# Edges sorted into source buckets on chip, then counted by one matmul per chunk and round into a PSUM bank named by a register

## What was changed

The edges are first sorted into eight buckets of 64 sources, on chip: VectorE finds each edge's bucket, TensorE counts the edges ahead of it (a triangular matmul), and 68 matmuls of one-hot rows move the edges' fields (destination, type, low bits of the source) to their places in 75 chunks, each of which belongs to one bucket. The counting then takes three rounds over the 75 chunks. In a round each chunk needs one matmul: 128 rows (64 sources times two types) by 512 destinations, added into the PSUM bank of its bucket, whose number TensorE loads from SBUF into a register, eight at a time. The destination rows are made once and kept. ScalarE reads five banks and VectorE three between rounds. The halves go to DRAM, and the total and the last type's counts are formed by reading them back. The third round's banks are read at the start of `graph_layers`, where the masks are now made too, between the first products. The diff, cut to its core:

```diff
...
+BUCKETS = 8
+CHUNKS = CH + BUCKETS - 1
+CW = CHUNKS + 1
+ROUTE_PIECES = 4
+KEY_PIECES = 5
+SMALL_BYTES = 8640
+KEY_PIECE = CHUNKS // KEY_PIECES
+ACT_BANKS = 5
...
+def grid(step):
+    return step * ROUND
...
+        def store_half(queue, slot, matrix, h, signal):
+
+            for q in range(2):
+                queue.dma_start(counts[slot, 64 * q:64 * (q + 1)], matrix[64 * h:64 * (h + 1), q:BUCKETS:2]).then_inc(signal, 16)
...
+            acc, w_raw, _ = split_early(early)
+            sp.wait_ge(wt_turned, 6)
+            sp.dma_start(acc, x).then_inc(res_in, 16)
+            sp.wait_ge(wt_turned, WT_GROUPS)
+            sp.wait_ge(wk_done, 1)
+            for p in range(3):
+                sp.dma_start(w_raw[:, p], weights[0, p]).then_inc(raw_in[p], 16)
+            sp.wait_ge(act_read, ACT_BANKS)
+            sp.wait_ge(dve_read, BUCKETS - ACT_BANKS)
+            store_half(sp, SLOT3, tally[0], 0, first_stored)
+            store_half(sp, SLOT3 + 1, tally[0], 1, first_stored)
+            sp.wait_ge(first_stored, 64)
+            sp.dma_start(total[:], counts[SLOT3]).then_inc(parts_in, 16)
+            sp.dma_start(part_count[:], counts[SLOT3 + 1]).then_inc(parts_in, 16)
...
-            for group in range(last):
-                pair, g = divmod(group, per_pair)
-                slot = group % 2
-                pool.wait_ge(rounded, group + 1)
-                if g == 0:
-                    if pair == 2:
-                        pool.wait_ge(total_done, 1)
-                    nc.gpsimd.tensor_tensor(sum_a[:, pair % 2], packed[:, slot], sum_b[:, pair % 2],
-                                            ALU.subtract).then_inc(unpacked, 1)
-                else:
-                    nc.gpsimd.tensor_tensor(packed[:, slot], packed[:, slot], whole[:, slot], ALU.subtract).then_inc(summed, 1)
...
-            for group, (_, end) in enumerate(spans):
-                act.wait_ge(hot_used, end)
-                if group >= 2:
-                    act.wait_ge(unpacked, group - 1)
-                for m in range(NB):
-                    copy(packed[:, group % 2, m], ps[:, group % 2, m], bias=SHIFT).then_inc(tile_read, 1)
...
+            for i in range(2):
+                act.wait_ge(counted, i + 1)
+                for b in range(ACT_BANKS):
+                    copy(tally[i][:, b], ps[:, b]).then_inc(act_read, 1)
...
+            nc.vector.tensor_tensor(in_bucket[:], bucket_up[:].unsqueeze(1).to_broadcast([P, BUCKETS, CH]),
+                                    bucket_f[:].unsqueeze(2).to_broadcast([P, BUCKETS, CH]), ALU.is_equal).then_inc(bucket_ready, 1)
...
-            def one_hot(pair, c, slot):
-                if pair == 0:
-                    nc.vector.tensor_scalar(src_hot[:, bass.ds(c, 1)], node_f[:], edge_f[:, 0, bass.ds(c, 1)], None, ALU.is_equal)
-                nc.vector.tensor_scalar(dst_hot[:, bass.ds(slot, 1)], node_f[:], edge_f[:, 1, bass.ds(c, 1)],
-                                        weight[:, pair, bass.ds(c, 1)], ALU.is_equal, ALU.mult).then_inc(hot_ready, 1)
...
-                nc.vector.tensor_scalar(has_edge[:, m], total[:, m], 1.0, None, ALU.min).then_inc(has_ready, 1)
-            nc.vector.tensor_reduce(most[:], total[:], mybir.AxisListType.XY, ALU.max).then_inc(most_ready, 1)
...
+            dve.wait_ge(prefix_done, 1)
+            step(nc.vector.tensor_scalar(bases[:, 0, 4:], totals, grid(128.0), -grid(128.0), ALU.add, ALU.add))
+            for i in range(3):
+                shift = 1 << i
+                step(nc.vector.tensor_tensor(bases[:, i + 1, 4:], bases[:, i, 4:], bases[:, i, 4 - shift:4 + BUCKETS - shift], ALU.add))
+            for k in range(BUCKETS):
+                ins = nc.vector.scalar_tensor_tensor(place_parts[:, k], prefix[:, k // 4, k % 4], bases[:, 3, 3 + k:4 + k],
+                                                     in_bucket[:, k], ALU.add, ALU.mult)
...
+            def hot(out, row, pairs, columns, width, op=ALU.is_equal):
+                return nc.vector.tensor_tensor(out.rearrange("p c (s w) -> p c s w", w=2), row_pairs(row, columns, width),
+                                               column_pairs(pairs, columns, width), op)
+
+            wide_piece = CH // ROUTE_PIECES
+            for i in range(ROUTE_PIECES):
+                part = slice(i * wide_piece, (i + 1) * wide_piece)
+                later(hot(slot_hot[:, part], neg_node[:, 0:P], slot_of[:, part], wide_piece, P))
+                step(hot(chunk_hot[:, part], pos[:, 0:CW], chunk_of[:, part], wide_piece, CW))
+                chunks = chunk_hot[:, part].rearrange("p c (s w) -> p c s w", w=2)
+                for a, field in enumerate((dst_field, src_field)):
+                    ins = nc.vector.tensor_tensor(fields_hot[:, part, a].rearrange("p c (s w) -> p c s w", w=2), chunks,
+                                                  column_pairs(field[:, part], wide_piece, CW), ALU.mult)
+                ins.then_inc(route_ready, 1)
...
+            def first_hot(i):
+                part = slice(i * KEY_PIECE, (i + 1) * KEY_PIECE)
+                hot(key_first[:, part], pos[:, 0:P], key_pair3[:, part], KEY_PIECE, P).then_inc(first_keys, 1)
+
+            def second_hot(i):
+                part = slice(i * KEY_PIECE, (i + 1) * KEY_PIECE)
+                hot(key_second[:, part, 0:64], pos[:, P:192], key_pair3[:, part], KEY_PIECE, 64)
+                hot(key_second[:, part, 64:P], pos[:, 0:64], key_pair4[:, part], KEY_PIECE, 64).then_inc(second_keys, 1)
+
+            def third_hot(i):
+                part = slice(i * KEY_PIECE, (i + 1) * KEY_PIECE)
+                hot(key_first[:, part], pos[:, 64:192], key_pair4[:, part], KEY_PIECE, P).then_inc(third_keys, 1)
+
+            def read_banks(i):
+                dve.wait_ge(counted, i + 1)
+                for b in range(ACT_BANKS, BUCKETS):
+                    nc.vector.tensor_copy(tally[i][:, b], ps[:, b]).then_inc(dve_read, 1)
+
+            first_hot(0)
+            for i in range(KEY_PIECES):
+                for c in range(i * KEY_PIECE, (i + 1) * KEY_PIECE):
+                    nc.vector.tensor_scalar(dst_hot[:, c], neg_node[:], neg_dst[:, c:c + 1], None, ALU.is_equal).then_inc(dst_ready, 1)
+                if i + 1 < KEY_PIECES:
+                    first_hot(i + 1)
+                if i == 0:
+                    dve.wait_ge(decoded, 1)
+                    step(nc.vector.tensor_scalar(kind3[:], kind3[:], -grid(64.0), 0.0, ALU.add, ALU.max))
+                    later(nc.vector.tensor_tensor(key3[:], key3[:], kind3[:], ALU.subtract))
+                    step(nc.vector.tensor_scalar(kind4[:], dst_up[:], -grid(512.0), 0.125, ALU.add, ALU.mult))
+                    step(nc.vector.tensor_tensor(key_pair4[:], key3[:].unsqueeze(2).to_broadcast([P, CW, 2]),
+                                                 kind4[:].unsqueeze(2).to_broadcast([P, CW, 2]), ALU.add))
+            second_hot(0)
+            read_banks(0)
+            for i in range(1, KEY_PIECES):
+                second_hot(i)
+            dve.wait_ge(act_read, ACT_BANKS)
+            dve.wait_ge(dve_read, BUCKETS - ACT_BANKS)
+            nc.vector.tensor_scalar(has_first[:], tally[0][:], 1.0, None, ALU.min)
+            for i in range(KEY_PIECES):
+                third_hot(i)
+            dve.wait_ge(parts_in, 32)
...
-                def chunk(index, start, stop):
-                    pe.wait_ge(hot_ready, index + (begin + 1))
-                    for m in range(NB):
-                        mm = nc.tensor.matmul(ps[:, bank, m], src_hot[:, bass.ds(index + lo, 1), m * P:(m + 1) * P],
-                                              dst_hot[:, bass.ds(index, 1)], start=start, stop=stop, skip_group_check=True)
-                    mm.then_inc(hot_used, 1)
...
+            half = BUCKETS // 2 * CH
+            pe.wait_ge(bucket_ready, 1)
+            for a in range(2):
+                nc.tensor.matmul(ps[:, a, 0:half], before_h[:], in_bucket[:, 4 * a:4 * (a + 1)], start=True, stop=False,
+                                 skip_group_check=True)
+            for k in range(BUCKETS):
+                mm = nc.tensor.matmul(sums[:, k], in_bucket[:, k], ones_h[:, 0:2], start=True, stop=True)
+            mm.then_inc(sums_done, 1)
+            pe.wait_ge(sums_copied, 1)
+            for k in range(BUCKETS):
+                nc.tensor.matmul(prefix[:, k // 4, k % 4], column_sums[0:CH, k:k + 1].to_broadcast([CH, P]), before_h[0:CH, 0:CH],
+                                 start=False, stop=k % 4 == 3, skip_group_check=True)
+            nc.tensor.matmul(totals, ones_h[0:CH + 1], column_sums[0:CH + 1], start=True, stop=True).then_inc(prefix_done, 1)
...
+            def route(i):
+                pe.wait_ge(route_ready, i + 1)
+                for c in range(i * CH // ROUTE_PIECES, (i + 1) * CH // ROUTE_PIECES):
+                    mm = nc.tensor.matmul(sorted_fields, slot_hot[:, c], fields_hot[:, c], start=(c == 0), stop=(c == CH - 1),
```

(120 more changed lines are left out.)

503 lines of the change are left out of this document (261 added, 242 removed).

## What the kernel has to compute

```python
edge_type_3 = jax.random.randint(key12, (8704,), 0, 3, jnp.int32)
edge_type_4 = jax.random.randint(key13, (8704,), 0, 4, jnp.int32)
x = _layernorm(x + gat(x, src, dst))                  # layer 0: softmax over the edges of a node
x = _layernorm(x + rgat(x, src, dst, edge_type_3))    # layer 1: the same by three relations
x = _layernorm(x + rgcn(x, src, dst, edge_type_4))    # layer 2: sums by four relations, three times
x = _layernorm(x + gcn(x, src, dst))                  # layer 3: sums scaled by degrees
```

## Baseline

| | before |
|---|---|
| median of three runs | 1819.23 us |
| the profiled execution's span | 1818.6 us |
| instructions | 26145 |
| PE (matmul) busy | 1761.3 us, 97% |
| PEld (weight load) busy | 1474.9 us, 81% |
| DVE (VectorE) busy | 1198.2 us, 66% |
| ACT (ScalarE) busy | 697.5 us, 38% |
| POOL (GpSimd) busy | 745.7 us, 41% |
| HBM read, written | 129.18 MB, 12.58 MB |

### Its profile

How to read it: one execution, slowest core, us unless ns; L and a number is a source line. 1 busy time by engine, 2 the same in 40 slices (tenths; PEclk the granted TensorE clock), 3 DMA queues, 4 the chain that set the end, 5 groups by cost and what they waited for, 6 DMA issues and landing times. The chain is left out here.

```text
span 1818.6 us, 26145 instructions
## 1 busy us (share of the span) xinstructions
PE 1761.3 (97%) x8849; PEld 1474.9 (81%) x8851; DVE 1198.2 (66%) x2259; ACT 697.5 (38%) x1105; POOL 745.7 (41%) x622
## 2 busy tenths in 40 slices
PE   8999899999999999998999899999999999999998
PEld 3444696999999998877986699987888888899977
DVE  9999666887887877666858846675324222434656
ACT  0112635444344344333366644333225223423231
POOL 1556441423424424211677775522244334334321
PEclk9999999999999999998999999899999999999999
DMA  1000641322313224122310032312222222222331
GB/s 21 1 23 35 246 165 52 96 61 88 92 57 96 82 67 147 53 70 84 121 57 1 1 107 76 96 58 65 76 90 79 76 90 90 79 85 91 99 128 53
DMA packets 54205, 143.22 MB, mean 79 GB/s; under 512 B 13780, under 2 KB 13908, under 8 KB 53076
## 3 DMA queue, kind: packets, MB, share of 16 engines
q1 hardware_dynamic: 47332, 108.48, 19.3%
q10 hardware_dynamic: 6768, 33.30, 5.2%
HBM read 129.18 MB, written 12.58 MB: 78 GB/s over the span
## 5 line engine op out<-in xcount | busy, mean ns | idle before, releaser
L779 POOL TENSOR_TENSOR w_pair<-early,w_pair 128x384 fp32r<-128x384 f32 x468 | 490.9, 1086 | 816.5 <-ACT w_pair L1498 816.4
L864 PE MATMUL ps<-w_pair,cols_x 128*128 128x384 f32 x2088 | 375.5, 336 | 0.6 <-DVE al_part L1920 0.6
L864 PEld LDWEIGHTS ps<-w_pair,cols_x 128*128 128x128 f32 x2088 | 362.0, 188 | 6.2 <-issue 3.4
L864 PE MATMUL ps<-w_pair,wide 128*128 128x384 f32 x1872 | 333.0, 337 | 4.7 <-DVE wide L1911 3.1
L864 PEld LDWEIGHTS ps<-w_pair,wide 128*128 128x128 f32 x1872 | 326.7, 189 | 10.3 <-DVE wide L1911 5.0
L1498 ACT ACTIVATE w_pair<-early 128x768 fp32r<-128x768 f32 x234 | 182.0, 838 | 313.7 <-PE ps L864 144.7
L1435 PE MATMUL ps<-wide,w_pair 128*128 128x512 f32 x972 | 227.3, 392 | 3.1 <-DVE wide L1911 3.1
L1435 PEld LDWEIGHTS ps<-wide,w_pair 128*128 128x128 f32 x972 | 181.1, 188 | 43.2 <-DVE wide L1911 5.5
L436 PE MATMUL count_ps<-early,src_hot 128*128 (+1 forms) x814 | 178.8, 382 | 8.0 <-DVE early L356 7.8
L436 PEld LDWEIGHTS count_ps<-early,src_hot 128*128 (+1 forms) x816 | 80.1, 98 | 106.2 <-issue 9.1
L356 DVE TENSOR_SCALAR early<-node_f,edge_f,weight 128x512 f16 x204 | 148.0, 775 | 0.0
(11 more groups left out here) (276 smaller groups left out, 2345.2 us busy)
## 6 DMA issues: line engine op xcount, KB each, us to landing
early<-weights SPq DMA_DIRECT2D x240, 384.0 KB, 3.1
edge_mask<-counts ACTq DMA_DIRECT2D x13, 512.0 KB, 3.3
multi<-attn ACTq DMA_DIRECT2D x8, 768.0 KB, 4.4
kept<-early ACTq DMA_DIRECT2D x3, 1536.0 KB, 6.1
counts<-out SPq DMA_DIRECT2D x7, 512.0 KB, 2.6
multi<-kept ACTq DMA_DIRECT2D x2, 1536.0 KB, 6.5
edge_mask<-masks ACTq DMA_DIRECT2D x5, 512.0 KB, 3.5
last_raw<-weights SPq DMA_DIRECT2D x6, 384.0 KB, 6.1
```

The costliest lines, as they stand in the source:

```text
L779: return nc.gpsimd.tensor_tensor(dst, whole, high.bitcast(F32), ALU.subtract)
L864: mm = nc.tensor.matmul(ps[:, m, 0:HW], left[:, a, k, m * P:(m + 1) * P], w_pair[:, slot_of[0], b, k, :], start=(k == 0 and a + b == 0), s ...
```

## On the chip

Run time went down by 4.4%.

The changed kernel took 1741.01 us (median of four runs, 1733.86 to 1744.87) beside 1820.57 us of the kernel before in the same comparison: a ratio of 0.9558, interval 0.9533 to 0.9582. That is 79.6 us less.

A forecast was written before the change was run, and what follows sets the result against it. TensorE was taken to bound the counting stage, with a chain of TensorE products behind it. The transposes would start near 132 us, 79 us earlier; less the returned mask work, net 71 us less: 1748 us, range 1726 to 1775.

The forecast's parts named there:

- Sort: Serial head before the counting: place until about 18 us, then one-hots of 16 us on VectorE; sort ends near 40 us.
- Round one: First counting round, bound by VectorE: 75 destination rows at 342 ns and five key pieces, 33 us, ending at 75 us.
- Rounds two and three: Later counting rounds: 16 us each plus 3.5 us for reading banks, reaching 115 us before register loads are added.
- register loads: In TensorE's stream, ten batches a round: 1 us a batch in the last two rounds, 15 to 20 us in all.
- The gaps: Reading banks between counting rounds: 3.5 us, from five ScalarE reads at about 612 ns.
- The way to slower: TensorE waits about 1.5 us per single bank number: 225 loads cost some 340 us, time about 2070 us; slower's chance 0.03.
- What came back: In graph_layers 64 mask transposes return, 4.8 us, with some 3 us of waits for masks and flag.

## Review

### Why the prediction was right, and which terms were off

**Main cause.** The kernel before counted edges with 816 matmuls of 215 ns each, a stage in which TensorE was busy nearly without a break (172.9 of the 174.8 us from 12.0 to 186.8 us), and the change replaces them by a sort of 68 short matmuls and three rounds of 75. The counting stage, from the program's start to the transposes of x, fell from 211.5 to 108.6 us, and the program from 1820.57 to 1741.01 us. The forecast was 1748 us, 71 us less, by that mechanism. It is right in direction and near in size partly because two errors cancelled: the stage got shorter by 103 us, not 79, and the first part of the layers gave back some 20 us, not 8. That the two errors cancelled is luck.

**Sort: too long in the forecast.** The forecast had the first one-hots at 18 us and the sort's end near 40 us. They began at 12.1 us and the sort ended at 31.5 us: 5.9 of the 8.5 us are the start, which was an estimate without a row behind it. The one-hots' own length was sized well, 14.3 us against 16, and so was what TensorE's weight transposes add behind them, 5.1 us against 6. Their length rests on the pairs: with a plain broadcast a one-hot of 2176 elements took 2.42 us instead of 1.29 us and the stage was 8 to 9 us longer.

**Round one: 28 us, not 35.** It is bound by VectorE, as forecast: TensorE's idle times in it, 4.5 us, end on destination rows. But the forecast priced a row by its mean duration, 342 ns. Fifteen of them took 4.02 us, 0.27 us each, since the engine starts one before the last has ended. The pace of a run of instructions comes from the length of the run, not from the mean of one.

**Rounds two and three: 20.4 us each; the forecast had 24, by the wrong split.** It said 16 us of matmuls and some 8 us of register loads (1 us for each of ten batches would be 10, but its sum has 17 us for all three rounds). With the banks as constants the rounds took 18.05 and 19.07 us, with the loads kept but unused 17.8 and 18.6 us: matmuls waiting for their bank number are about 1 us a round, 0.7 us in round three if the gap ahead of it is counted in and 1.3 us if not. Some 2 to 3 us a round, which the forecast did not have, are the clock. Behind the gap between rounds, where TensorE waits for eight banks to be read, the granted clock was 0.50 (1.2 GHz) from 66 to 70 us, and 11 matmuls ran in 4 us where 20 run at full clock. With zero-adding matmuls in the gaps it stayed at 1.00 and the rounds took 17.3 and 18.2 us, 1.2 and 2.1 us more than 75 times 0.215 us. The gaps were sized well: 3.6 us against 3.5.

**The way to slower: the price of a load was too high.** The forecast's worst case was 1.5 us for each single load, 340 us in all. With 225 single loads right before their matmuls the program took 1787.45 us: 46 to 50 us over the changed kernel and still 33 us under the kernel before. A load costs about 0.27 us where TensorE sets the pace; in round one part of it is hidden in the waits for VectorE.

**What came back: forecast 8 us, measured 20.5.** From the transposes of x to the first aggregation of head 0 the kernel before takes 78.4 us, the changed one 98.9 us. The forecast counted the mask transposes and small waits. They are there: with the stores moved, the stretch was 84.7 us, 6.3 us over the kernel before. The other 14 us were not in the forecast at all. The sync engine issues its DMAs in order, and the change put the stores of the masks and of the fourth type's counts, which wait for VectorE's results, ahead of weight loads that could have gone; it sat 15.5 and 21.8 us at them. The weights came late, ScalarE waited 18.27 us for them, and TensorE stood still for 3.15 and 10.22 us. With both stores behind the loads the two idle times went and the program took 1722.11 us, 15.3 us less than the changed kernel in the same comparison; each store moved alone removed its own idle time (1726.77 us for the fourth type's, 1730.43 us for the masks', beside 1737.36 us with neither moved).

**What stays open.** From the first aggregation to its end the changed kernel took 1524.6 us in one profile and 1530.0 us in another, the kernel before 1528.7 us. The granted clock from 1050 to 1080 us was 0.94 in the first and 0.83 in the second, but over more profiles the two don't go together: the version with only the mask stores moved had 0.89 and took 1524.8 us, the one with both groups moved 0.98 and 1528.8 us. Over the profiles of all variants it is 1524.6 to 1532.8 us, and where the spread comes from is open. It also covers any effect on the whole time of a stage that is 1 us shorter.

### What to carry to other kernels

A change that makes an early stage shorter pulls everything behind it forward, and a queue that issues in order then shows its order: before adding a store to a queue, look for what stands behind it and could go first, and put the loads that a product needs ahead of stores that wait for compute. Price a run of equal instructions by the pitch of the run, not by one's mean duration. A gap of a few microseconds in TensorE's work can cost its own length and then some time at half clock (here 3.6 us, and then 6.8 us at 0.50); count both for each barrier, and try harmless matmuls in the gap where it can't be closed. Here they won back 3.1 and 2.2 us of the rounds and cost 1.5 us a gap.

### What the runs showed of the hardware

- Behind a gap of 3.6 us between rounds, in which TensorE waited 0.7 us and then ran eight single-row clears, the granted clock fell to 0.50 for 6.8 us, although from 40 us on round one, with idle times of 0.2 to 0.9 us between its matmuls, had kept 1.00. With eight more matmuls in the gap, which made it 5.1 us long, it stayed at 1.00. A single idle time of 1.72 us in the counting of the kernel before left it at 1.00 too.
- Loading bank numbers into TensorE's registers, eight in a batch and some matmuls ahead, costs nothing visible while the numbers are unused (17.80 us for a round against 18.05 without), 0.7 to 1.3 us a round when they address the matmuls, and 0.27 us a matmul when each is loaded right before its use.
- A VectorE comparison that makes 2176 16-bit elements took 1.29 us with each per-edge value stored twice and read in pairs, and 2.42 us with the value read as a plain broadcast.
